# Feed-forward weights quantised among attention's last steps, the last batch turned in fp32 from its own buffer, and the setup block taken out

**Profiler page.** The page is one execution under the profiler, slowest core; times in us unless marked ns, Lnnn a source line. Parts: engine busy times, 40 slices in busy tenths (PEclk is TensorE's granted clock), DMA queues, the critical chain, the costliest instruction groups (busy, mean ns, idle before and its releaser), DMA issues. The chain is left out here.

```text
span 1423.9 us, 29590 instructions
## 1 busy us (share of the span) xinstructions
PE 1253.1 (88%) x8705; PEld 995.0 (70%) x8710; DVE 1036.8 (73%) x2790; ACT 771.5 (54%) x1949; POOL 557.3 (39%) x838
## 2 busy tenths in 40 slices
PE   4899999999884899999999999999999999934866
PEld 2778888888773777887877787777788788821223
DVE  5666666667645877888877878867878878664986
ACT  3333333333232666776766676766676776625853
POOL 1543333333232874454453454443543544500014
PEclk9999999999997899999999999999999999977986
DMA  6323112320204500010010000010010000102215
GB/s 233 104 93 104 69 36 103 119 75 16 89 1 148 171 2 2 2 32 1 1 32 2 2 31 2 1 33 1 2 31 2 16 2 20 58 15 64 59 60 177
DMA packets 51048, 71.61 MB, mean 50 GB/s; under 512 B 4498, under 2 KB 43667, under 8 KB 48852
## 3 DMA queue, kind: packets, MB, share of 16 engines
q1 hardware_dynamic: 50340, 69.60, 14.7%
q10 hardware_dynamic: 560, 0.20, 0.1%
HBM read 57.07 MB, written 12.72 MB: 49 GB/s over the span
## 5 line engine op out<-in xcount | busy, mean ns | idle before, releaser
L1082 POOL TENSOR_SCALAR scores<-scores,att_rinv 128x128 f32<-128x128 f32 (+3 forms) x512 | 265.8, 536 | 190.6 <-DVE att_rinv L1295 190.6
L1144 ACT ACTIVATE scores<-scores,att_top 128x128 f32<-128x128 f32 (+3 forms) x512 | 281.5, 553 | 85.4 <-DVE att_top L1277 85.1
L1277 DVE CUSTOM_DVE_ANT_0 scores<-ps_y,w_bias_b,w_null_s 128x128 f32<-128x128 f32 x448 | 229.3, 547 | 80.3 <-PE ps_y L1425 73.5
L301 POOL TENSOR_TENSOR act_w<-act_g,wide_w 128x512 f32<-128x512 f32 x64 | 105.8, 1653 | 282.0 <-DVE act_g L454 267.5
L1152 ACT ACTIVATE keep<-ps_up 128x128 f32<-128x128 f32 (+3 forms) x256 | 112.0, 438 | 170.7 <-PE ps_up L1436 167.4
L1436 PE MATMUL ps_up<-ident,scores 128*128 128x128 f32 x1280 | 190.8, 275 | 7.8 <-DVE keep L1305 7.0
L214 ACT ACTIVATE hid_hi<-hid 128x512 fp32r<-128x512 f32 x80 | 50.5, 632 | 245.5 <-DVE hid L472 245.5
L1436 PEld LDWEIGHTS ps_up<-ident,scores 128*128 128x128 f32 x1280 | 151.4, 141 | 28.5 <-issue 13.7
L1447 PE MATMUL ps_a<-keep,w_val 128*64 128x128 f32 x2560 | 170.1, 280 | 0.7 <-DVE keep L1305 0.7
L1447 PEld LDWEIGHTS ps_a<-keep,w_val 128*64 128x64 f32 x2560 | 138.9, 138 | 21.6 <-issue 18.6
L1513 PE MATMUL ps_gate<-w_wo,o_t 128*128 128x256 f32 x512 | 139.6, 392 | 0.0
(11 more groups left out here) (315 smaller groups left out, 2942.8 us busy)
## 6 DMA issues: line engine op xcount, KB each, us to landing
wide_w<-token_w_dram SPq DMA_DIRECT2D x16, 1024.0 KB, 4.6
x_raw<-in_x_t_dram SPq DMA_DIRECT2D x8, 512.0 KB, 3.7
x_nat<-in_x_nat_dram SPq DMA_DIRECT2D x8, 512.0 KB, 4.6
x_dram<-x_nat SPq DMA_DIRECT2D x8, 512.0 KB, 2.9
w_x1t<-x_dram SPq DMA_DIRECT2D x8, 512.0 KB, 4.3
c_dram<-out_raw SPq DMA_DIRECT2D x8, 512.0 KB, 3.2
c2t<-c_dram SPq DMA_DIRECT2D x8, 512.0 KB, 3.6
x_tile<-x_dram SPq DMA_DIRECT2D x8, 512.0 KB, 4.4
```

The lines of the kernel that those rows point to most:

```text
L301: nc.gpsimd.tensor_tensor(act_w[:, k % 2], act_g[:, k % 2], wide_w[:, k], ALU.mult).then_inc(sem.act_w_ready, 1)
L1082: nc.gpsimd.tensor_scalar(s, s, rinv[:, pp, q, hh:hh + 1], 0.0, ALU.mult, ALU.add).then_inc(sem.p_normed, 1)
L1144: nc.scalar.activation(s, s, ACT.Exp, scale=-1.0, bias=top[:, pp, q, hh:hh + 1], accum_out=lsum[:, pp, q, hh:hh + 1]).then_inc(sem.exp_don ...
L1277: dve.tensor_tensor_reduce(scores_of(pp, hh, q), psS[:, hh, 0:n], bias_of(w, h)[:, CAUSAL[q]:CAUSAL[q] + n], 1.0, null_s[:, par, q, h:h + ...
```

**Old kernel.**

| | before |
|---|---|
| time, median of 3 runs | 1423.92 us (1421.58 to 1424.39) |
| the profiled execution's own time | 1425.79 us |
| its span | 1423.9 us |
| mean granted TensorE clock | 0.958 of full speed |
| busy share of the span | PE 88%, PEld 70%, DVE 73%, ACT 54%, POOL 39% |

**Task.**

```python
def _L1_ffn_ref(x, clip_x, clip_down, w_gate, w_up, w_down):
    QMAX = 127.0
    ...
    def _act_fake_quant(x, clip_factor):
        scale = jax.nn.sigmoid(clip_factor) * jnp.max(jnp.abs(x)) / QMAX
        return jnp.clip(_ste_round(x / scale), -QMAX - 1.0, QMAX) * scale

    def _weight_fake_quant(w):
        scale = jnp.max(jnp.abs(w), axis=1, keepdims=True) / QMAX
        return jnp.clip(_ste_round(w / scale), -QMAX - 1.0, QMAX) * scale
    xq = _act_fake_quant(x, clip_x[0])
    gate = jnp.einsum('bsh,ih->bsi', xq, _weight_fake_quant(w_gate))
    up = jnp.einsum('bsh,ih->bsi', xq, _weight_fake_quant(w_up))
    h = _act_fake_quant(jax.nn.silu(gate) * up, clip_down[0])
    return jnp.einsum('bsi,hi->bsh', h, _weight_fake_quant(w_down))
...
x = x + _L0_ffn_ref(_L0_cond_ref(x, ...), ...)
x = x + _L1_ffn_ref(_L1_cond_ref(x, ...), ...)

```

**Modification.** The quantising of the weights is cut into pieces (scales, quantise, widen), which DVE does in steps 29 to 31 of the last batch and between its six copies of the tail. PE turns the first and second weight as soon as its own work is done, into other PSUM banks. The last batch's output is normed in two parts, half of its multiplication by g_out moves from POOL to DVE, and the batch isn't stored: PE turns it in fp32 straight from `out_raw`. What the setup block did is done at the end of the attention block, with a first partition reduction on POOL ahead of the one whose value is used, and a SiLU of two values on ACT at the block's end. In the first half of the feed-forward the last batch comes first; each other batch is turned in fp32 as loaded, then quantised by ACT out of PSUM and widened to bf16 by POOL (by DVE for the first), where before it was quantised and widened by ACT, turned in bf16 and copied out by ACT. The turn of the next batch stands behind the first of six products instead of the third.

```diff
@@ -1070,8 +1070,8 @@
                 sp.wait_ge(sem.ttr_done, UNITS * (B - 1) + 40)
                 load_ffn_weights(sp, dram, w, sem)
                 store(B - 2)
-                store(B - 1)
-                sp.wait_ge(sem.c2_stored, 16 * B)
+                spread_down_scales(sp, dram, w, sem)
+                sp.wait_ge(sem.c2_stored, 16 * (B - 1))
...
@@ -1131,8 +1131,11 @@
                     if j % 4 == 0:
                         pool.wait_ge(sem.rinv_ready, PAIRS * B + (i - NLAG) // 4 + 1)
                     normalise(J, j)
+                pool.wait_ge(sem.c2_ready, 2)
+                nc.gpsimd.partition_all_reduce(w.ffn.c2_all[:], w.c2_max[:, 0, 0:1], P, RMAX)
                 scale_out(B - 1, 0)
-                scale_out(B - 1, 1)
+                pool.wait_ge(sem.c2_one, 1)
+                nc.gpsimd.partition_all_reduce(w.ffn.c2_all[:], w.ffn.c2_one[:], P, RMAX).then_inc(sem.c2_all, 1)
...
+                act.wait_ge(sem.clip_in, 32)
+                nc.scalar.activation(w.squash[:], w.ffn.clip[:], ACT.Exp, scale=-1.0).then_inc(sem.clip_exp, 1)
                 for i in range(PLAG):
                     if i % 4 == 3:
...
@@ -1258,9 +1263,12 @@
                         null_weights(B - 1)
                 projected(B - 1)
                 turned_weights_out(act, nc, w, ps, sem)
+                nc.scalar.activation(w.ffn.curve[:], w.ffn.clip[:], ACT.Silu)
...
+                def last_batch_out():
+                    norm = lambda *stages: layer_norm(nc.vector, out_raw, stat, mean_var, work, seed, stages)
+                    dve.wait_ge(sem.out_ready, 2 * B - 1)
+                    norm(0)
+                    dve.wait_ge(sem.out_ready, 2 * B)
+                    norm(1)
+                    norm(2, 3, 4, 5, 6).then_inc(sem.out_normed, 1)
+                    norm(7)
+                    dve.drain()
+                    part = out_raw[:, 2:4]
+                    nc.vector.tensor_tensor(part, part, w.g_out[:].unsqueeze(1).broadcast_to([P, 2, H]), ALU.mult
+                                            ).then_inc(sem.c2_last, 1)
+                    dve.drain()
+                    nc.vector.tensor_reduce(w.c2_max[:, 1, B - 1:B], part.rearrange("p t n -> p (t n)"), X, ALU.max,
+                                            apply_absolute_value=True)
+                    largest(B - 1, 0)
+                    dve.drain()
+                    nc.vector.tensor_reduce(w.ffn.c2_one[:], w.c2_max[:].rearrange("p h b -> p (h b)"), X, ALU.max
+                                            ).then_inc(sem.c2_one, 1)
+                    dve.wait_ge(sem.c2_all, 1)
+                    scale_of(dve, nc, w.x_scale[:, 0:1], w.x_scale[:, 1:2], w.ffn.c2_all[:], w.squash[:, 0:1])
+                    nc.vector.tensor_scalar(w.in_scale[:], w.ffn.scale[:, 0:2 * IC], w.x_scale[:, 0:1], None, ALU.mult)
+                    dve.drain()
...
                             keys_lo(b + 1, 1 - par)
+                    elif i == 29:
+                        ffn.scales(0)
+                    elif i == 30:
+                        ffn.scales(1)
+                    elif i == 31:
+                        ffn.quantise(0, 0)
+                        ffn.quantise(0, 1)
...
                         null_weights_lo(B - 1)
-                quantise_ffn_weights(dve, nc, w, sem)
-                norm_out(B - 1)
-                largest(B - 1, 0)
-                largest(B - 1, 1)
+                    if i == 0:
+                        ffn.widen(0)
+                    if i == 1:
+                        ffn.quantise(1, 0)
+                    if i == 2:
+                        ffn.quantise(1, 1)
+                        ffn.widen(1)
+                    if i == 3:
+                        ffn.scales(2)
+                    if i == 4:
+                        ffn.squash()
+                    if i == 5:
+                        ffn.quantise(2, 0)
+                        ffn.widen(2)
+                last_batch_out()
...
-                pe.wait_ge(sem.out_ready, 2 * B)
+                pe.wait_ge(sem.ttr_done, UNITS * B)
+                turn_ffn_weights(pe, w, ps, sem, 0)
                 pe.wait_ge(sem.pa_ready, STEPS * B)
                 pe.wait_ge(sem.pb_ready, STEPS * B)
-                turn_ffn_weights(pe, w, ps, sem)
+                turn_ffn_weights(pe, w, ps, sem, 1)
+                pe.wait_ge(sem.out_ready, 2 * B)
+                turn_ffn_weights(pe, w, ps, sem, 2)
+                pe.wait_ge(sem.c2_scaled, 2 * (B - 1) + 1)
+                pe.wait_ge(sem.c2_last, 1)
+                turn_inputs(pe, w, ps, out_raw[:]).then_inc(sem.cqt_done, 1)
...
-def quantise_ffn_weights(dve, nc, w, sem):
+def spread_down_scales(sp, dram, w, sem):
+    sp.wait_ge(sem.down_scale_ready, 1)
+    for c in range(HC):
+        sp.dma_start(dram.down_scale[c * P:(c + 1) * P].rearrange("(p a) -> p a", a=1),
+                     w.ffn.scale[:, 2 * IC + c:2 * IC + c + 1]).then_inc(sem.down_scale_out, 16)
+    sp.wait_ge(sem.down_scale_out, 16 * HC)
+    sp.dma_start(w.down_scale[:], dram.down_scale.partition_broadcast(P)).then_inc(sem.down_scale_in, 16)
...
+    def scales(n):
         at = slice(n * IC, (n + 1) * IC) if n < 2 else slice(2 * IC, 2 * IC + HC)
+        if n == 0:
+            nc.vector.memset(most[:], 1.0)
+            dve.drain()
...
         dve.drain()
-        nc.vector.tensor_scalar(scale[:, at], most[:, at], 1.0 / Q, None, ALU.mult)
+        last = nc.vector.tensor_scalar(scale[:, at], most[:, at], 1.0 / Q, None, ALU.mult)
+        if n == 2:
+            last.then_inc(sem.down_scale_ready, 1)
         dve.drain()
         nc.vector.reciprocal(inv[:, at], scale[:, at])
+    def quantise(n, half):
         dve.drain()
         if n < 2:
-            for c in range(IC):
+            for c in range(3 * half, 3 * half + 3):
                 r = P if c < IC - 1 else IB
                 nc.vector.tensor_scalar(w8[0:r, n, c], raw[0:r, n, c],
                                         inv[0:r, n * IC + c:n * IC + c + 1], None, ALU.mult)
-            dve.drain()
...
+    def widen(n):
+        dve.drain()
...
+        else:
             nc.vector.tensor_copy(wq_d[:], w8_d[:])
         dve.drain()
         dve.nop(nofuse=True).then_inc(sem.wq_ready, 1)
+    def squash():
+        dve.wait_ge(sem.clip_exp, 1)
+        nc.vector.tensor_scalar(w.squash[:], w.squash[:], 1.0, None, ALU.add)
+        dve.drain()
+        nc.vector.reciprocal(w.squash[:], w.squash[:])
+        dve.drain()
+    ffn = Names()
+    ffn.scales, ffn.quantise, ffn.widen, ffn.squash = scales, quantise, widen, squash
+    return ffn
...
-    return [bank[:, n].bitcast(BF16) for bank in (ps.gate, ps.up, ps.y) for n in range(2)]
-def turn_ffn_weights(pe, w, ps, sem):
+    return [bank[:, n].bitcast(BF16) for bank in (ps.y, ps.up, ps.gate) for n in range(2)]
...
-    for n in range(2):
-        pe.wait_ge(sem.wq_ready, n + 1)
+    pe.wait_ge(sem.wq_ready, n + 1)
...
+def turn_inputs(pe, w, ps, c2):
+    for c, bank in enumerate((ps.a1, ps.a2)):
+        for t in range(TT):
+            last = pe.transpose(bank[:, t * P:(t + 1) * P], c2[:, t, c * P:(c + 1) * P], w.ident[:])
+    return last
...
-def setup_ffn(nc, dram, w, ps, sem):
+def ffn_in_phase(nc, dram, w, hid, ps, sem):
...
+        c2t = sb("c2t", [P, 2, TT, H])
+        c8 = sb("c8", [P, HC, S], I8)
+        cq_t = sb("cq_t", [P, 2, HC, S], BF16)
+        silu = sb("silu", [P, 2, S])
...
+                def load(n, par):
+                    if not known(n, 3):
+                        sp.wait_ge(sem.cqt_done, n - 1)
+                        settle(sp)
+                    c2 = dram.c2[n - 1]
+                    sp.dma_start(c2t[:, par], c2.rearrange("(t p) n -> p t n", p=P)).then_inc(sem.c2_in[par], 16)
+                load(1, 1)
+                load(2, 0)
+                with sp.Fori(1, B // 2 - 1) as j:
+                    load(2 * j + 1, 1)
+                    load(2 * j + 2, 0)
+                    settle(sp)
+                load(B - 1, 1)
+                sp.wait_ge(sem.down_scale_in, 16)
...
-            @block.scalar
-            def _(act):
-                def quantise(f, par):
-                    act.wait_ge(sem.c2_in, 16 * (f + 1))
-                    if not known(f, 2):
-                        act.wait_ge(sem.cqt_done, f - 1)
-                    nc.scalar.activation(c8[:], c2t[:, par], ACT.Copy, scale=w.x_scale[:, 1:2]
+                def quantise(n, c):
+                    act.wait_ge(sem.cqt_done, n + 1)
+                    if not known(n, 1):
+                        act.wait_ge(sem.cq_ready, n)
+                    nc.scalar.activation(c8[:, c], (ps.a1, ps.a2)[c][:], ACT.Copy, scale=w.x_scale[:, 1:2]
                                          ).then_inc(sem.c8_ready, 1)
-                    act.wait_ge(sem.c8_ready, f + 1)
-                    nc.scalar.activation(cq[:, par], c8[:], ACT.Copy).then_inc(sem.cq_ready, 1)
-                def turned_out(f, par):
```

(169 more changed lines are left out.)

50 lines of the change are left out of this document (4 added, 46 removed).

**Effect.** New time over old: 0.9833, so faster.

The kernel took 1399.51 us (median of 4 runs, 1398.35 to 1401.99) where the kernel before took 1424.16 us (1421.58 to 1424.85, also 4 runs): 24.7 us less by the medians. The ratio, estimated from all these runs, is 0.9833, with a 95% interval from 0.9818 to 0.9848. The profiled execution took 1398.35 us, its span is 1396.6 us and its mean granted clock 0.962.

What follows compares the result with a forecast made beforehand. One chain from attention's last product to the first hidden values was taken to set the end. Gain 29.5 - 4 - 3 - 1.5 = 21 us, giving 1403 us, range 1396 to 1412; faster 0.95.

Steps and rivals of the forecast that it cites:

- the chain: From the last batch's ready output to the first hidden values: 44.5 us before, 15 after, so 29.5 us removed.
- attention's end: Weight work in steps 29 to 31 holds up the last reciprocals, POOL, PE and the last copies: 4 us lost.
- the first batch: First feed-forward batch: PE's fp32 turn of the next one waits for a load, stalling about 4 us, 3 more than before.
- the later batches: Feed-forward: fp32 turns ahead of the second product may cost 0.2 us in each later batch, 1.5 us in all.
- The new chain: Norm 5.8, multiplication and maxima 3.3, reduction 0.5, scales and block's end 1.2, quantising to SiLU 4: 15 us.
- The wrong term: Partition reduction in the new chain: 0.5 us, its first call having already been paid.
- The prediction's counter-case: No gain: the reduction's 7.6 us return twice behind POOL work, each batch stalls over 1 us: 1425 us; slower 0.03.

**Why the kernel became faster, and where the prediction was right and wrong.**

The main cause: the chain from the ready output of the last batch to the first hidden values fell from 44.5 to 17.8 us, in three parts of nearly equal size. DVE no longer has weights to quantise behind that output (8.9 us). The scales come 4.4 instead of 12.6 us after the last maximum (8.2 us), as the partition reduction no longer waits for a block of its own: before, 3.3 us passed until the last batch's store had landed and the block began, and 8.1 more until POOL's reduction started. And the last batch is in PSUM, turned, when its scale is there (8.8 us). Against that, attention ends 5.2 us later, and the batches of the feed-forward's first half take 2.9 us less in all. Two runs size two of the parts: with the weight work put back in one stretch the kernel took 1406.5 us, with the last batch sent through DRAM again 1407.2 us, against 1399.3 us, on the same chip, for a kernel like the one after that only lacks POOL's first reduction. (In the traces, without the loop's turns, these are 6.0 and 6.8 us.) The setup block was not put back alone; its part is read from the two traces. ACT's load of a function table (1.28 us), which stood ahead of the first SiLU before and lies in attention's end now, had run beside PE's first product, so it is worth 0.2 us at most.

The prediction said 1403 us, within 1396 to 1412, and the kernel took 1399.5 us. It names this chain and its three parts, and the main mechanism was right. Its four terms were all off: the chain saved 26.7 us where 29.5 were put, attention's end cost 5.2 for 4, the first batch 0.8 for 3, and the later batches saved 3.7 us where a cost of 1.5 was put. The traces add up to 26.7 - 5.2 - 0.8 + 3.7 + 0.2 (the rest) = 24.6 us, where the prediction had 21. That the total came out within 4 us is partly luck, as the misses cancelled in part (4.0 us one way, 7.4 the other).

**The new chain, said to be 15 us, took 17.8.** The wrong term was the partition reduction, put at 0.5 us since its first call had "already been paid". From the last maximum's reduction at 1267.74 to its result it took 3.4 us. With POOL's first reduction, whose value nothing uses, taken out, the time was the same, 1399.3 us, so a first call made early saves nothing. What it waited for is a switch: in the kernel after and the six kernels derived from it, whenever a partition reduction followed an elementwise multiplication of POOL, it started 5.6 to 6.0 us behind that one's end (6.6 once), of which 3.0 us stuck out here; with no multiplication in between it started 0.1 us behind its input, and the kernel took 1395.5 us. By the Trainium skill, GPSIMD Engine Reference, section 2.1 Instruction dispatch, the first call to a freshly loaded kernel of GpSimd pays an instruction-memory load of about 6 us that no profile row shows. The trace agrees in size (5.6 to 6.0 us, in no row) but not in that only a first call pays: the cost stood ahead of the second reduction too (5.87 us). That each of them is such a load isn't shown. The prediction's counter-case had this mechanism (the cost comes back at each reduction behind other POOL work) but with the full 7.6 us twice. It came back hidden for the most part, and not at all in the feed-forward's second half, where the reduction started 0.1 us behind its input although POOL had cast seven batches ahead of it:

```profile
1326.48 1.04 POOL L1897 CAST cq_t<-c 128x1024 bf16<-128x1024 int8 x1 [6.46 <-PE ps_up L1960]
1339.96 0.36 POOL L2022 PARTITION_ALL_REDUCE hid_most_all<-hid_most  x1 [12.44 <-DVE hid_most L2068]
```

The multiplication that stayed on POOL cost 1.0 us more, by holding up one of DVE's normalisations; the norm took 6.8 us where 5.8 were put. The other terms of this chain came out close: the second half's multiplication and the maxima took 2.4 us where 3.3 were put, scales and block end 1.1 for 1.2, quantising to hidden values 4.1 for 4.

**Attention's end, said to be 4 us later, was 5.2 later.** The cause is as foretold. Scales in steps 29 and 30 and six quantisations in step 31 pushed the last reciprocals back by 3.6 us (8.0 us behind the start of the last batch's step 29 before, 11.7 after), and POOL, which normalises by them, then took 5.0 us for its last eight pieces instead of 4.1 while DVE quantised and cast beside it. With the pieces taken out, the 24.6 us from step 29 to the ready output were back. So the net worth of moving 15 us of work is 6 to 7 us, for the pieces fit only partly into idle time.

**The first batch's wait for a load, said to cost 3 us more, cost 0.8.** The wait itself was not there: the load was in as PE finished its first products, 3.8 us behind its issue where the prediction took up to 6.4, and no idle time of PE stands ahead of the turn. What stood ahead of the second hidden values was the fp32 turn: 1.97 us at half of TensorE's full clock (granted 0.50). With the turn moved behind the third product, the second hidden values came 1.70 us behind the first instead of 3.48. Before, the step took 2.67 us, as DVE waited for a SiLU behind ACT's quantising and widening of the next batch. The rows before, then after:

```profile
1303.23 0.75 DVE L1856 SCALAR_TENSOR_TENSOR ffn_hidden<-ps_up,w_in_scale,silu 128x512 f32<-128x512 f32 x1 [1.92 <-ACT silu L1831]
```

```profile
1276.01 1.97 PE L1803 MATMUL ps_a<-ident,c2t 128*128 128x128 f32 x8
...
1279.80 0.75 DVE L1917 SCALAR_TENSOR_TENSOR ffn_hidden<-ps_up,w_in_scale,silu 128x512 f32<-128x512 f32 x1 [2.73 <-PE ps_up L1960]
```

The 6.4 us were the slowest load of the kernel before; it was issued 2.1 us behind the broadcast of the down scales (1285.61), which now goes out with attention's last steps. That the broadcast was what slowed it is argued from those times and not tried.

**The later batches, said to cost 0.2 us more each, cost 0.6 us less in six of the seven.** This is the step that failed in sign, and the largest miss: 3.7 us saved where 1.5 more were forecast. DVE sets this stretch: its twelve operations of a batch take 7.5 us. Before, the period was 8.1 to 8.2 us six times, and 7.5 in the last batch, which has no next one to prepare. ACT's quantising and widening then stood in one gap of 2.2 us between SiLUs, and DVE ran dry once a batch:

```profile
1324.46 0.73 DVE L1856 SCALAR_TENSOR_TENSOR ffn_hidden<-ps_up,w_in_scale,silu 64x512 f32 x1
...
1327.62 0.75 DVE L1856 SCALAR_TENSOR_TENSOR ffn_hidden<-ps_up,w_in_scale,silu 128x512 f32 x1 [0.59 <-ACT silu L1831]
...
1332.63 0.73 DVE L1856 SCALAR_TENSOR_TENSOR ffn_hidden<-ps_up,w_in_scale,silu 64x512 f32 x1
```

After, its period is the work itself, with no idle row:

```profile
1322.33 0.73 DVE L1917 SCALAR_TENSOR_TENSOR ffn_hidden<-ps_up,w_in_scale,silu 64x512 f32 x1
1322.99 1.26 DVE L1926 TENSOR_REDUCE w_hid_max<-ffn_hidden  x2
1324.18 1.39 DVE L1917 SCALAR_TENSOR_TENSOR ffn_hidden<-ps_up,w_in_scale,silu 128x512 f32 x2
...
1329.84 0.73 DVE L1917 SCALAR_TENSOR_TENSOR ffn_hidden<-ps_up,w_in_scale,silu 64x512 f32 x1
```

The fp32 turn is longer (8 transposes in 1.04 us, 0.62 in bf16), yet it lies where DVE has two maxima in a row to find (1.26 us), and so no wait of DVE shows. Two conditions had to be met at once: with the turn behind the third product instead of the first, and ACT's quantising one SiLU later, the period was 8.15 us, with the widening on ACT 8.25 us, and each of these alone gives back the whole saving (from the first hidden values to the last maximum 65.9 and 68.4 us, 65.85 before and 62.94 after). What DVE's own new order did there was not tried. The prediction costed the new work on PE and left out what was taken from ACT and where DVE had slack.

**A part that no forecast of the change could hold.** 2.7 us of the 27.3 us between the two profiled spans come from turns of the attention loop. Such a turn took 1.7 to 2.3 us or 3.3 to 3.6 us beyond a plain batch; one execution had both lengths. By the Trainium skill, Runtime: NRT & Kernel Launch, section Instruction fetch mechanics, a taken branch to a target outside the fetched window makes the engine wait for that page; the trace agrees in that PE idles for 2.0 us at such a turn with nothing that it waits for in the profile (the profile's "issue"); that a fetch fills this time isn't shown. The long turns are those at which TensorE's granted clock fell right after this idle time. In the kernel before it stood at 0.50 from 750 to 752 us of the span, in the kernel after it stayed at 1.00 at the same turn, and over such a batch PE was busy for 96.6 us instead of 95.1. The same twenty matmuls behind the turn, before and after:

```profile
749.23 2.35 PE L1447 MATMUL ps_a<-keep,w_val 128*64 128x128 f32 x20
```

```profile
749.78 1.31 PE L1498 MATMUL ps_a<-keep,w_val 128*64 128x128 f32 x20
```

In all eight profiled kernels each of the two last turns is long where the batch's granted clock is 0.98 and short where it is 1.00. Why the clock fell at one turn and not at the next, behind idle times of nearly the same length (1.9 to 2.1 us at the long turns, 1.7 to 2.3 at the short ones), stays open.

Open as well: in the kernel before, POOL's reduction began 8.1 us behind the start of the setup block, 2.1 us or more above what the switch took elsewhere but once. Two small stores of scales ran beside it; that they slowed it wasn't tried.

**What to carry to other kernels.**

Cut the chain at its events and ask of each piece which engine could have begun it earlier: here the weights, POOL's switch and the load each waited only because something stood ahead of them in program order. Where one engine sets a phase, look at each idle row of it before costing new work on others; here an operation of 1.04 us on PE cost nothing while VectorE had 1.26 us of its own work queued, and one of 1.06 us in the wrong gap of ScalarE cost 0.75 us a batch. Don't put an elementwise operation on GpSimd right ahead of a partition reduction that something waits for.

**What the runs showed of the hardware.**

- GpSimd needed 5.6 to 6.0 us (6.6 once) between the end of an elementwise multiplication and a partition reduction, in no row of its own; behind casts the reduction started 0.1 us behind its input. A reduction done ahead for warmth was worth nothing once a multiplication followed: 1399.29 us without it, 1399.51 with it.
- One VectorE normalisation (tensor_scalar, 128x256 fp32 in SBUF) took 1.41 us instead of 0.41 beside a GpSimd multiplication of 1.26 us, and 0.41 with that taken away. By the Trainium skill, SBUF — State Buffer, section SBUF: two separate sides, GpSimd and some of VectorE's operations share a pair of ports under an exclusive lock, held for a whole instruction. The rows agree: only the one operation beside GpSimd's was long, both started at 1263.61, and the next began at 1264.9, when GpSimd's had ended.
- The turn of a loop of two batches cost 1.7 to 2.3 us or 3.3 to 3.6 us, both lengths in one execution; at the long ones the granted clock fell to 0.50 right after an idle time of PE of 1.9 to 2.1 us.
- The eight fp32 transposes of 128x128 took 1.97 us at a granted clock of 0.50 and 1.04 us at 1.00.
